# Sharing the K, V and Q projection copies between VectorE and ScalarE in an adaLN attention and MoE layer

**Profile.** The page is one execution under the profiler, slowest core; times in us unless marked ns, Lnnn a source line. Parts: engine busy times, 40 slices in busy tenths (PEclk is TensorE's granted clock), DMA queues, the critical chain, the costliest instruction groups (busy, mean ns, idle before and its releaser), DMA issues.

```text
span 3914.4 us, 46661 instructions; the slowest of 8 cores (3890.2 to 3914.4 us)
## 1 busy us (share of the span) xinstructions
PE 2705.0 (69%) x17938; PEld 1422.1 (36%) x17938; DVE 1047.2 (27%) x2081; ACT 1033.8 (26%) x1284; POOL 358.9 (9%) x388
## 2 busy tenths in 40 slices
PE   3444476858576767768586666299999999996610
PEld 1111143525344444435252423244444444442210
DVE  2554511121202020211212325512232323221132
ACT  1221315243251608061524401221111111110021
POOL 1011100000000000000000000011111111101023
PEclk9766687979797989989797787599999999997755
DMA  8799710010101020201000354077777877743201
GB/s 161 166 199 197 147 21 3 10 13 6 17 5 18 1 22 1 23 1 20 3 9 4 65 129 86 1 76 68 67 69 66 77 69 67 69 44 43 43 32 54
DMA packets 374556, 212.84 MB, mean 54 GB/s; under 512 B 326210, under 2 KB 350786, under 8 KB 367170
## 3 DMA queue, kind: packets, MB, share of 16 engines
q0 software_dynamic: 343568, 151.05, 32.9%
q1 hardware_dynamic: 29618, 50.43, 4.2%
q10 hardware_dynamic: 1152, 8.39, 0.5%
HBM read 352.48 MB, written 8.39 MB: 92 GB/s over the span
## 4 chain that ended last, share of the span: by engine, by line
PE 54%; ACT 18%; DVE 12%; DMA 8%; issue 5%; POOL 2%; DVEq 1%; ACTq 0%; POOLq 0%
PE p L224 41%; ACT pt L673 15%; PE ps L224 13%; DMA wm_bf<-wmod 6%; DMA pslab<-proj_w 1%; DVE sc L592 1%; DVE bno L358 1%; ACT h L466 1%; DVE pt L582 1%; DVE h L866 1%; DVE h L412 1%; DMA wo_bf<-wo_t 1%; DVEq L1128 1%; DVE bno L821 1%; DVE qg L574 1%
## 5 line engine op out<-in xcount | busy, mean ns | idle before, releaser
L224 PE MATMUL p<-h,webf 128*128 128x512 bf16 x4096 | 901.8, 384 | 8.1 <-DVE wbc L301 8.1
L673 ACT ACTIVATE pt<-ps,bias_g,consts 128x1024 bf16<-128x1024 f32 x512 | 616.6, 1204 | 137.1 <-PE ps L224 96.7
L224 PEld LDWEIGHTS p<-h,webf 128*128 128x128 bf16 x4096 | 404.1, 99 | 504.2 <-issue 32.3
L224 PE MATMUL p<-vtm,pt 128*128 128x129 bf16 x4096 | 341.0, 230 | 198.7 <-ACT pt L673 195.9
L224 PEld LDWEIGHTS p<-vtm,pt 128*128 128x128 bf16 x4096 | 264.5, 102 | 436.1 <-issue 434.6
L968 ACT ACTIVATE silu_r<-p,befm 128x512 bf16<-128x512 f32 x256 | 175.9, 687 | 750.2 <-PE p L224 738.1
L224 PE MATMUL ps<-qg,kg 128*128 128x512 bf16 x1024 | 330.7, 413 | 3.6 <-ACT bias_g L622 3.6
L224 PE MATMUL p<-h,qkvbf 128*128 128x512 bf16 x1024 | 252.6, 390 | 86.2 <-ACT h L466 36.7
L982 DVE TENSOR_TENSOR tmp_bf<-silu_r,wbc 128x512 bf16<-128x512 bf16 x224 | 155.0, 692 | 540.2 <-ACT silu_r L968 528.6
L200 POOL DMA_DIRECT2D webf<-expert_w x128 | 146.1, 1142 | 1010.0 <-PE p L224 868.3
L224 PE MATMUL ps<-wm_bf,sfm 128*1 128x512 bf16 x384 | 149.0, 543 | 127.7 <-DMA wm_bf<-wmod 127.7
(11 more groups left out here) (149 smaller groups left out, 2156.5 us busy)
## 6 DMA issues: line engine op xcount, KB each, us to landing
webf<-expert_w POOLq DMA_DIRECT2D x128, 512.0 KB, 6.6
xst<-xb SPq DMA_DIRECT2D x48, 1024.0 KB, 6.9
wm_bf<-wmod POOLq DMA_DIRECT2D x96, 512.0 KB, 12.1
qkvbf<-wq_t POOLq DMA_DIRECT2D x32, 256.0 KB, 4.2
wo_bf<-wo_t POOLq DMA_DIRECT2D x32, 256.0 KB, 16.6
pslab<-proj_w POOLq DMA_DIRECT2D x32, 256.0 KB, 9.3
yout<-xout ACTq DMA_DIRECT2D x8, 1024.0 KB, 3.9
qkvbf<-wk_t POOLq DMA_DIRECT2D x16, 256.0 KB, 4.7
```

Of the source, the lines that this page charges most:

```text
L224: e.matmul(o, l, r, start=st, stop=sp), inc=inc, waits=waits)
L673: em = s_op(lambda e, sb=sb, g=g: e.activation(pt[:, sb, :], PS[:, sb * 2:(sb + 1) * 2, :], AF.Exp, bias=bias_g[:, g % 2:g % 2 + 1], scale ...
```

**Old kernel.**

| | us |
|---|---|
| median of 2 runs | 3915.66 (3915.3 to 3916.03) |
| profiled execution: time | 3915.97 |
| profiled execution: span of the slowest core (core 1) | 3914.4 |
| spans of the 8 cores | 3890.2 to 3914.4 |
| TensorE busy on core 1 | 2705.0 (69%) |
| VectorE busy on core 1 | 1047.2 (27%) |
| ScalarE busy on core 1 | 1033.8 (26%) |

**Reference program.**

```python
h = _layernorm(x, axis=-1) * (1 + ca) + sa          # x: (2, 4096, 2048)
x = x + ga * _L0_attn_ref(h, wq, wk, wv, wo)
h = _layernorm(x, axis=-1) * (1 + cb) + sb
x = x + gb * _L0_ffn_ref(h, ...)                    # 8 experts, top 2, projection, RMS norm
...
def _L0_attn_ref(hidden_states, wq, wk, wv, wo):    # 16 query heads, 8 K/V heads, HEAD_DIM 128
    q = hidden_states @ wq.T
    k = hidden_states @ wk.T
    v = hidden_states @ wv.T
    ...
    attn = jnp.einsum('bhqd,bhkd->bhqk', q, k) * scale
    attn = jax.nn.softmax(attn.astype(jnp.float32), axis=-1).astype(q.dtype)
    out = jnp.einsum('bhqk,bhkd->bhqd', attn, v)
    return out.transpose(0, 2, 1, 3).reshape(b, s, HIDDEN) @ wo.T
```

**Patch.** Of the 8 K copies, the 8 V copies and the 4 Q copies of a group, those with an even number are now made by ScalarE, the others stay on VectorE. The waits for a copy name the semaphore of the engine that makes it. Two copies of V are waited for where one was (2 and 3; 6 and 7).

```diff
         for tcb in range(8):
-            k_ev[tcb] = v_op(lambda e, tcb=tcb: e.tensor_copy(
-                kg[:, tcb * 512:(tcb + 1) * 512], pb(tcb)),
-                inc=True, waits=[("sT", kmm)])
+            if tcb % 2 == 0:
+                k_ev[tcb] = ("sS", s_op(lambda e, tcb=tcb: e.copy(
+                    kg[:, tcb * 512:(tcb + 1) * 512], pb(tcb)),
+                    inc=True, waits=[("sT", kmm)]))
+            else:
+                k_ev[tcb] = ("sV", v_op(lambda e, tcb=tcb: e.tensor_copy(
+                    kg[:, tcb * 512:(tcb + 1) * 512], pb(tcb)),
+                    inc=True, waits=[("sT", kmm)]))
...
-                w = [("sV", k_ev[tcc // 4])]
+                w = [k_ev[tcc // 4]]
...
         for bk in range(8):
-            v_ev[bk] = v_op(lambda e, bk=bk: e.tensor_copy(
-                vtm[:, bk * 4:(bk + 1) * 4, 0:128],
-                pb(bk).rearrange("p (c f) -> p c f", c=4)),
-                inc=True, waits=[("sT", vmm)])
+            if bk % 2 == 0:
+                v_ev[bk] = ("sS", s_op(lambda e, bk=bk: e.copy(
+                    vtm[:, bk * 4:(bk + 1) * 4, 0:128],
+                    pb(bk).rearrange("p (c f) -> p c f", c=4)),
+                    inc=True, waits=[("sT", vmm)]))
+            else:
+                v_ev[bk] = ("sV", v_op(lambda e, bk=bk: e.tensor_copy(
...
                 if dc == 0:
-                    w.append(("sV", v_ev[3]))
+                    w.append(v_ev[2])
+                    w.append(v_ev[3])
...
         for h in range(2):
             for qb in range(2):
-                q_ev[(h, qb)] = v_op(lambda e, h=h, qb=qb: e.tensor_copy(
-                    qg[:, h, qb * 512:(qb + 1) * 512], P[h * 2 + qb][:, :]),
-                    inc=True, waits=[("sT", qmm)])
+                if (h * 2 + qb) % 2 == 0:
+                    q_ev[(h, qb)] = ("sS", s_op(lambda e, h=h, qb=qb: e.copy(
+                        qg[:, h, qb * 512:(qb + 1) * 512], P[h * 2 + qb][:, :]),
+                        inc=True, waits=[("sT", qmm)]))
+                else:
+                    q_ev[(h, qb)] = ("sV", v_op(lambda e, h=h, qb=qb: e.tensor_copy(
...
         for kc in range(8):
             w_extra = []
+            if kc == 0:
+                w_extra += [v_ev[6], v_ev[7]]
...
-                waits=[("sV", k_ev[kc]), ("sT", prev_nb)] + w_extra +
+                waits=[k_ev[kc], ("sT", prev_nb)] + w_extra +
                       ([("sT", B.n("sT"))] if kc == 0 else []))
...
-                        w += [("sV", v_ev[7]), ("sV", q_ev[(h, qb)]),
+                        w += [v_ev[6], v_ev[7], q_ev[(h, qb)],
```

More of the change, by code:

```diff
@@ L602, in build_program @@
                 qg[:, h, ch * 512:(ch + 1) * 512]),
-                inc=True, waits=[("sV", q_ev[(h, ch)]), ("sT", prev_nb)])
+                inc=True, waits=[q_ev[(h, ch)], ("sT", prev_nb)])
             lm = mm(PS[0:1, 0, :], ones_col_bf[:, 0:1], pt[:, 0, 0:512],
@@ L640, in build_program @@
                     if kp == 0:
-                        w += [("sV", v_ev[7]), ("sV", q_ev[(h, qb)]),
+                        w += [v_ev[6], v_ev[7], q_ev[(h, qb)],
                               ("sV", bias_rdy), ("sS", bias_rdy_s)]
                     if (h, qb) == (0, 0) and kp < 2:
-                        w += [("sV", v_ev[7]), ("sV", bias_rdy),
+                        w += [v_ev[6], v_ev[7], ("sV", bias_rdy),
                               ("sS", bias_rdy_s)]
@@ L681, in build_program @@
                         avw.append(("sV", prev_av_ev))
-                        avw.append(("sV", q_ev[(1, 1)]))
+                        avw.append(q_ev[(1, 1)])
                     pend = (u, avw)
```

**Outcome.** Faster: a run takes 0.92% less time than it did.

| | before | after |
|---|---|---|
| median of all runs, us | 3915.7 (26 runs) | 3902.31 (27 runs) |
| lowest run, us | 3909.75 | 3873.37 |
| profiled execution: time / span of its slowest core, us | 3915.97 / 3914.4 | 3878.29 / 3876.6 |
| spans of the 8 cores, us | 3890.2 to 3914.4 | 3856.3 to 3876.6 |

The ratio after to before is 0.9908, with a 95% interval of 0.9887 to 0.993: about 36 us less (0.0092 x 3915.7; by the interval, 27 to 44 us), or 3880 us. The two medians differ by less because they hold runs in which one die of the chip ran at a lower clock, more of them after than before; the ratio leaves those out.

The account below looks back on a forecast made before the run. TensorE was taken as held up by PSUM banks being emptied or by VectorE behind its own copies. Two savings of 1.54 us make 3.08 us for each of 8 groups, 24.6 us in all: 3891 us, range 3874 to 3909 us.

Parts of the forecast that it names:

- The two pauses: TensorE's waits before and after Q: each ends two copies sooner, 1.54 us, 3.08 us for each of 8 groups, 24.6 us.
- The K copies: After K, V waits only for the copy of bank 0, 1.23 us; another engine merely makes it, so nothing is gained.
- The clock, the step that failed: Q's 64 matmuls: the clock may add or take as much, 14.00 us at 1.00 against 16.70 us at 0.84.
- losses: Shorter pauses drop the clock in more projections: 21.6 us leaves 3912 us; the same loss in K projections gives 3934 us.

**Why the prediction was right, and where the rest came from.**

**What the change gained.** It made the kernel 0.92% faster, some 36 us. The main cause is that two pauses of TensorE in each of eight attention groups were roughly halved because two engines empty the PSUM banks side by side: the pause before the Q projection went from 3.46 to 1.86 us and the one after it from 3.97 to 2.34 us, mean of all cores, 25.8 us in the eight groups. The second cause is TensorE's clock, 6.2 us: in the traced executions 21 of 64 Q projections (8 cores, 8 groups) ran partly at half clock before, none after.

**The two pauses.** The prediction gave each pause two copies of 0.77 us, 24.6 us in all. That was the right mechanism and nearly the right size: 8 x (1.60 + 1.63) = 25.8 us. ScalarE was taken at 687 ns a copy at most, from an activation of the same shape; it needed 586 ns, so VectorE's 692 ns ended the waits. Each half works alone: with only the V copies shared, the pause before Q was 1.86 us and the kernel 24.7 us faster, the clock's part included; with only the Q copies shared, the pause after Q was 2.34 us and the kernel 12.1 us faster, though Q itself lost 4.8 us.

**The K copies.** That they bring next to nothing directly was right: V waits for bank 0 alone, and the pause went from 1.24 to 1.11 us, 1.0 us in all, because ScalarE's first copy is 0.1 us shorter. With only the K copies shared the kernel was even 12.1 us slower (11.0 us by the timelines, of them 7.7 us in the Q projections, of which 47 of 64 then ran slow). Why a change in the K copies raised that number stays open.

**The clock, the step that failed.** The prediction had seen one Q projection of 16.70 us at a clock of 0.84 beside one of 14.00 us at 1.00, and said that the clock might add or take as much. In its sum the clock stood at nothing, and the only cases that it worked out were losses: that shorter pauses make the clock drop in more Q projections, 21.6 us, and the same again in the K projections. The runs show the opposite for Q, and the K projection moved by 0.08 us a group. A Q projection of 64 matmuls takes 13.97 us at a granted clock of 1.00 (all of it at 2.4 GHz) and 14.9 to 16.9 us where the clock was at 1.2 GHz for a part of it, a mean of 0.92 to 0.82. What the engine did before it fell is the same each time: it had been busy with the V projection at a granted clock of 1.00, and then stood still for 3.4 us; the clock fell within that pause or right at its end, at the earliest 1.97 us after V's last matmul. The same stood ahead of the projections that kept their clock, so the pause lets the clock fall but does not alone decide that it does. With all copies shared exactly as in the changed kernel, but Q waiting for the last V copies so that the pause was 3.4 us again, 59 of 64 were slow and the kernel took some 27 us more. With a pause of 1.8 us none was slow, in either of two kernels, 128 projections. The mean of Q fell from 14.69 to 13.92 us: 0.77 x 8 = 6.2 us that belong to the V half of the change. That the measured 3880 us, 11 us under the forecast, still lies in the range is owed to the range's width: no gain from the clock or from the stages around it had been worked out.

The Trainium skill, page TensorE: Matmul & The Clock Gate, section "HAM oscillation — how this bites in real kernels", describes waits between bursts of matmuls that throttle the engine again, so that the next burst starts cold. By that rule, a shorter pause gives clock back instead of taking it, and the traces agree: 21 slow projections before, none after. The same page says under "What's actually happening" that the count of slow matmuls varies between runs of one kernel. No run here shows that, since there is one trace of each kernel; between the cores of the execution traced before, it was one to four slow Q projections.

**The sum.** 24.6 us forecast; 1.2 us more from the two pauses; 1.0 us from the pause before V; 6.2 us from Q's clock; some 2.6 us from the K projection and the scores stage (0.08 + 0.25 us a group). That is 35.6 us, against 35.7 read off the timelines and 36.0 from the ratio of times.

**What stays open.** The scores stage, which nobody touched, took 98.63 to 100.12 us a group in the six kernels measured: before, after, and four with a part of the change. Over eight groups that is up to 12 us, more than the 6.2 us of Q's clock, so the last few us of the sum are not explained, only located. Within a kernel, groups in which TensorE spent more of that stage at half clock took longer: on the mean of the first seven groups the time at half clock in it was 10.8 us where the stage was shortest and 17.1 us where it was longest. Why it differs between kernels was not isolated. Pauses between 1.8 and 3.4 us were not tried.

**What to carry to other kernels.**

Where TensorE waits for PSUM banks that one engine empties in turn, count only the copies that its next matmul waits for; sharing those with an idle engine nearly halved the wait here (3.46 to 1.86 us), and sharing the K copies, of which only the first is waited for, took 0.13 us off it. Then look at the granted clock of the matmuls right behind the pause: a pause of 3.4 us cost up to 2.9 us more after its end (16.9 against 14.0 us for 64 matmuls). And a change that touches one place can come with other clocks elsewhere: with the K copies shared alone, Q took 7.7 us more in its eight groups. So judge a small change by the stages of the trace and not by the total alone.

**What was not expected of the hardware.**

- With the same code in Q and the same pause of 3.4 us before it, four kernels (before; with the Q copies shared alone; with the K copies shared alone; with all shared and the pause kept) had 21, 37, 47 and 59 of 64 Q projections at a lowered clock, in one traced execution of each.
- The clock did not fall after the pause but within it or right at its end, 1.97 to 3.44 us after the last V matmul in all 164 cases; the matmuls behind the pause then paid for it.
- ScalarE and VectorE copying from different PSUM banks at the same time did not slow each other: 586 and 692 ns, the latter as when VectorE worked alone. The Trainium skill, page PSUM — Partial Sum Buffer, section "Specifications (TRN2)", states that both can access PSUM in parallel at full rate unless they meet in a bank; the trace agrees.
- The changed kernel's eight cores were far more alike in the attention stage than before: from the start of the first K copy of the first group to that of the last one of the eighth 1457.5 to 1460.4 us, against 1490.4 to 1498.4 us.
